# A state-space layer on one core: weights in two load groups, other work between product and scan, and scalings moved in ScalarE's order

## The chip, the core and the metric

The kernel runs on one core of a Trainium2 chip. The metric is the device time of one execution in microseconds (us). A core has TensorE (PE, with its weight loads shown apart as PEld), VectorE (DVE), ScalarE (ACT), GpSimd (POOL) and SyncE (SP), which here only starts DMAs. Each engine runs its own instructions in order, and they meet through semaphores.

## What is computed

The input is 64 sequences of 750 frames by 64 features. The reference, cut to what matters:

```
h  = spliced frames @ weight.T + bias          # 64 x 250 tokens x 128
x  = layernorm(h)                              # z in the kernel
out = 0.5 * (mamba_f(x) + flip(mamba_b(flip(x))))
h  = h + layernorm(out + x) * ln_g + ln_b
h  = h + layernorm(h)                          # the last block adds nothing within a width of 128

mamba(x):  xi, z = split(x @ in_proj)          # 256 channels each
           xc    = silu(conv4(xi) + conv_b)
           dt, B, C = split(xc @ x_proj)       # rank 8, 16 states, 16 states
           delta = softplus(dt @ dt_w + dt_b);  A = -exp(A_log)
           h_t   = exp(delta_t * A) * h_(t-1) + delta_t * B_t * xc_t     # 256 x 16 states
           y     = (sum over states of h_t * C_t + xc * D) * silu(z);  return y @ out_proj
```

(The last block's one-hot parts lie past the 128 columns, so of it only the layernorm is added.)

## The kernel before, in words

The 64 sequences are cut into 32 chunks of two (500 tokens). A chunk goes through two phases, d = 0 (forward) and d = 1 (backward), so `PHASES` is 64. A phase has 16 units k, one for each pair of states r = k // 2 and half of the channels. A unit n works on a tile of 128 channels by 1000 (two states, 500 steps):

- ACT, `decay(n)`: two exponentials write `da` (L679), three units ahead of the scan.
- PE, `fill_g(n)`: writes B, spread over the channels, into the PSUM tile `g_ps[n % 2]`, once scan n - 2 has left it. For the pairs r in `TURNED` (2, 4, 6, 7) the eight scalings `make_w` of ACT (L625) have made u times B already (`w`), and PE transposes it into `g_ps` (L333).
- DVE, `times_b(n)`: for the other four pairs a product u times `g_ps`, in place (L910).
- DVE, `scan(n)`: the recurrence, h from `da` and `g_ps` (L923).
- POOL, `times_c(n)`: h times C (L824), where the loop's unit k runs `times_c(n - 1)`.
- PE, `add_up(n - 3)`: transposes and sums it into `y_ps` (L333).

Between these stand the steps of the next phase: the convolution (L366), `silus` (L573) and the gate's matmuls and silus (L375, L580) at k = 4, x_proj, dt_proj, softplus at k = 7, the product u = delta * xc on POOL (`make_u`, L801, units 9 and 10) and its transposes and copies (`turn_u`, `ut_copy`, L612, units 12 and 13). Further there are the steps of the last phase (`gated`, L936, units 10 and 11) and of the chunk before: out projection (`out_proj`, L428, copied out by `out_half`, L643) in units 13 and 15 of d = 0; adding z (`add_z`, L829), statistics (L896, L900), `power` (the inverse root on POOL, L772 to L779), `residual` (three products and sums on POOL, L834 to L838) and a second round of statistics in d = 1. All is ordered by hand: constants at the top of the file, such as `STATS_Q = (1, 7)`, give a phase and a unit, and the table `W_ACT` gives for each turned pair how many scalings ACT makes in which unit. Nothing is reordered when the kernel is built. The matmul results of all steps but `g_ps` and `y_ps` go through two PSUM banks `m_ps` in turn; a step may write a bank only when the step two before it has been copied out.

Ahead of the loops stands a setup: SP issues all weight loads, all on the semaphore `loaded`; DVE multiplies convolution taps and input weights (`convw`), ACT and DVE make A = -exp(A_log) (`a_neg`), and the first chunk's front part is done with nothing beside it.

Of the kernel before, what the change touches and what calls it, by code (L numbers as in the profile page):

```python
# [44 lines left out]
STATS_Z, POW_Z, NORM_Z = (0, 1), (0, 3), (0, 7)  # L45
ADD_Z, STATS_Q, POW_Q, NORM_Q = (1, 6), (1, 7), (1, 8), (1, 9)
# [4 lines left out]
W_ACT = {2: [(-2, 4), (-1, 4)], 4: [(0, 2), (1, 2), (2, 2), (3, 2)], 6: [(6, 3), (7, 2), (8, 3)], 7: [(9, 3), (10, 3), (11, 2)]}  # L51
# [83 lines left out]
def audio_tower_kernel(nc, x_t, tok_w, tok_b, dirs, ln_g, ln_b, eye, eye3, minus_eye, out):  # L135


    with ExitStack() as ctx:
# [64 lines left out]
        loaded = sem("loaded")  # L203
# [65 lines left out]
        def _(sp):  # L269
# [3 lines left out]
            for dst, src in loads:  # L273
                sp.dma_start(dst, src).then_inc(loaded, 16)
# [29 lines left out]
            sp.wait_ge(setup_dve, SETUP_DVE)  # L304
# [19 lines left out]
        def _(pe):  # L324
# [148 lines left out]
            pe.wait_ge(loaded, LOADED)  # L473
            pe.wait_ge(setup_dve, SETUP_DVE)
# [62 lines left out]
        def _(act):  # L537
# [169 lines left out]
            for m in range(PHASES):  # L707
                i, d = divmod(m, 2)
                front = m + 1 < PHASES
                for k in range(UNITS):  # L710
# [33 lines left out]
                    for op in w_ops(W_ACT, m, k):  # L744
                        make_w(*op)
# [140 lines left out]
        def _(dve):  # L886
# [64 lines left out]
            dve.wait_ge(setup_act, 1)  # L951
            dve.tensor_scalar(a_neg[:], a_neg[:], -1.0, None, ALU.mult).then_inc(setup_dve, 1)

            for m in range(PHASES):
                i, d = divmod(m, 2)
                for k in range(UNITS):
                    n = UNITS * m + k
                    if m > 0 and k in (GATED0, GATED1):
# [70 lines left out]
```

## Time and profile before

| | |
|---|---|
| time, 3 runs | 3254.13 us median (3252.90 to 3254.91) |
| span of the profiled execution | 3253.7 us |
| DVE busy | 3007.5 us, 92% |
| ACT busy | 3002.9 us, 92% |
| POOL busy | 2947.8 us, 91% |
| PE busy | 2942.6 us, 90%, mean granted clock 0.959 |
| HBM | 88 GB/s over the span |

The profiled execution's time is its span, 3253.7 us, which lies within the runs; no other time is known for it. All four engines are busy nine tenths of the span, so the shares do not tell which one sets the time: that is read from who waits, and where. The kernel repeats every chunk, 98.9 us in the middle of the span. In the rows below a phase d = 1 runs to 1038.5 us, and a phase d = 0 from 1038.5 to 1087.8 us.

### The profile page before, as it was taken

How to read it: one execution, taken by the hardware profiler on the slowest of the kernel's cores; microseconds unless marked ns; L12 is line 12 of the kernel's file. 1: busy time of each engine (PE TensorE's matmuls, PEld its weight loads, DVE VectorE, ACT ScalarE, POOL GpSimd, SP SyncE). 2: the span in 40 equal slices, each digit the busy share in tenths (PEclk: the TensorE clock that was granted, in tenths of full speed). 3: DMA queues.
4: the chain of work that ended last, by engine and by line, in shares of the span. 5: the costliest groups of instructions: out<-in, count | busy, mean ns of one | idle time of the engine just before them, and what ended most of it. 6: DMA issues, size and time to landing. Idle time of an engine off the chain costs nothing.

```text
span 3253.7 us, 53223 instructions
## 1 busy us (share of the span) xinstructions
PE 2942.6 (90%) x18304; PEld 2247.0 (69%) x18304; DVE 3007.5 (92%) x2453; ACT 3002.9 (92%) x5633; POOL 2947.8 (91%) x1829
## 2 busy tenths in 40 slices
PE   6899999999999999999999999999999999999985
PEld 3677767767767767767777677677677676776774
DVE  4999999999999999999999999999999999999995
ACT  5999999999999999999999999999999999999984
POOL 3899999999999999999999999999999999999996
PEclk9999999999999999999999999999999999999998
DMA  2223222222322232222232222332222322322221
GB/s 83 94 78 100 94 86 95 84 94 92 96 86 91 83 98 91 92 92 91 84 98 91 91 92 78 96 97 92 92 91 79 101 93 90 92 83 92 90 84 44
DMA packets 102208, 290.53 MB, mean 89 GB/s; under 512 B 11371, under 2 KB 36150, under 8 KB 101942
## 3 DMA queue, kind: packets, MB, share of 16 engines
q1 hardware_dynamic: 101942, 287.12, 27.5%
q8 instruction: 150, 2.46, 0.3%
q14 instruction: 116, 0.95, 0.1%
HBM read 276.84 MB, written 10.24 MB: 88 GB/s over the span
## 4 chain that ended last, share of the span: by engine, by line
PE 47%; ACT 24%; DVE 14%; issue 11%; POOL 2%; SPq 0%; DVEq 0%; DMA 0%; ACTq 0%; POOLq 0%
PE y_ps L333 14%; ACT da L679 9%; PE g_ps L333 8%; PE m_ps L366 7%; DVE hc L923 7%; ACT w L625 6%; DVE g_ps L910 5%; PE m_ps L375 4%; PE m_ps L428 4%; ACT L666 3%; PE m_ps L382 2%; PE m_ps L343 2%; PE m_ps L389 2%; PE m_ps L333 2%; PE g_ps L452 2%
## 5 line engine op out<-in xcount | busy, mean ns | idle before, releaser
L824 POOL TENSOR_TENSOR hc<-hc,c_all 128x1000 f32<-128x1000 f32 x1024 | 2349.1, 2314 | 215.3 <-DVE hc L923 204.3
L923 DVE TENSOR_TENSOR_SCAN hc<-da,g_ps 128x1000 f32<-128x1000 f32 x1024 | 2244.9, 2225 | 133.6 <-PE g_ps L333 64.5
L679 ACT ACTIVATE da<-delta,a_neg 128x498 f32<-128x498 f32 x2048 | 1331.4, 699 | 5.4 <-DVE hc L923 4.6
L333 PEld LDWEIGHTS y_ps<-ident,hc 128*125 128x125 f32 x8192 | 1057.0, 196 | 270.6 <-issue 181.5
L333 PE MATMUL y_ps<-ident,hc 128*125 128x128 f32 x8192 | 1125.1, 282 | 17.2 <-POOL hc L824 16.2
L625 ACT ACTIVATE w<-ut,bt 125x256 f32<-125x256 f32 x2048 | 892.1, 496 | 0.4
L333 PE MATMUL g_ps<-ident,w 125*128 125x125 f32 x4096 | 572.6, 285 | 226.0 <-DVE hc L923 217.4
L333 PEld LDWEIGHTS g_ps<-ident,w 125*128 125x128 f32 x4096 | 468.3, 147 | 273.7 <-DVE hc L923 255.2
L910 DVE TENSOR_TENSOR g_ps<-u,g_ps 128x1000 f32<-128x1000 f32 x512 | 608.6, 1189 | 43.6 <-PE g_ps L453 43.6
L366 PE MATMUL m_ps<-zt,convw 128*128 128x500 f32 x1024 | 473.2, 584 | 0.9 <-ACT zt L562 0.9
L366 PEld LDWEIGHTS m_ps<-zt,convw 128*128 128x128 f32 x1024 | 189.0, 190 | 152.0 <-issue 122.0
L666 ACT ACT_TABLE_LOAD x191 | 245.1, 1283 | 3.4
L452 PE MATMUL g_ps<-dbl,pick 96*128 96x500 bf16 x512 | 198.6, 388 | 7.6 <-DVE hc L923 7.6
L453 PE MATMUL g_ps<-dbl,pick 96*128 96x500 bf16 x512 | 196.1, 383 | 0.0
L801 POOL TENSOR_TENSOR u<-delta,xc 128x500 f32<-128x500 f32 x128 | 159.3, 1245 | 19.4 <-ACT delta L598 19.4
L580 ACT ACTIVATE gate<-m_ps 128x500 f32<-128x500 f32 x128 | 75.2, 588 | 74.9 <-PE m_ps L375 74.9
L389 PE MATMUL m_ps<-dbl,dtw 8*128 8x500 f32 x256 | 132.3, 622 | 0.2 <-ACT bt L606 0.2
L428 PEld LDWEIGHTS m_ps<-outw,yg 128*125 128x125 f32 x1024 | 119.0, 187 | 15.7 <-ACT ut L612 9.4
L428 PE MATMUL m_ps<-outw,yg 128*125 128x128 f32 x1024 | 124.0, 274 | 6.3 <-ACT ut L612 5.2
L412 PE MATMUL m_ps<-xc,skipw 128*128 128x500 f32 x256 | 129.4, 587 | 0.0
L375 PE MATMUL m_ps<-zt,inw 128*128 128x500 f32 x256 | 122.3, 598 | 7.3 <-ACT xc L573 7.3
L612 ACT ACTIVATE ut<-m_ps 125x512 f32<-125x512 f32 x128 | 75.3, 589 | 50.2 <-PE m_ps L333 50.2
(58 smaller groups left out, 2202.3 us busy)
## 6 DMA issues: line engine op xcount, KB each, us to landing
c_all<-c_rows SPq DMA_DIRECT2D x512, 500.0 KB, 3.6
xin<-x_t SPq DMA_DIRECT2D x32, 375.0 KB, 7.5
out<-out_sb SPq DMA_DIRECT2D x32, 250.0 KB
c_rows<-dbl SPq DMA_DIRECT2D x64, 31.2 KB, 1.6
c_all<-f_conv_w SPq DMA_DIRECT2D x1, 512.0 KB
c_all<-b_conv_w SPq DMA_DIRECT2D x1, 512.0 KB
hc<-f_in_w SPq DMA_DIRECT2D x1, 128.0 KB
inw<-f_in_w SPq DMA_DIRECT2D x1, 128.0 KB
```

The costliest lines, as they stand in the source:

```text
L333: return pe.matmul(dst, src, ident[0:rows, 0:rows], start=first, stop=last, is_transpose=True, skip_group_check=True)
L366: mm = pe.matmul(columns(m), convw[d][:, k, db * 128:(db + 1) * 128], moving, start=k == 0, stop=k == TAPS - 1)
L375: pe.matmul(columns(m), inw[d][:, db * 128:(db + 1) * 128], moving, start=True, stop=True).then_inc(job_filled, 1)
L389: pe.matmul(m[:, 0:TC], dtw[DT0:XR, p % 2, db * 128:(db + 1) * 128], dbl[p % 2][DT0:XR, :], start=True, stop=True).then_inc(job_filled, 1)
L428: mm = pe.matmul(m[0:TP, j * DM:(j + 1) * DM], yg[n // 2][:, n % 2, at:at + TP], outw[:, n // 2, n % 2, :], start=n == 0, stop=n == 3)
L452: pe.matmul(g[:, LEAD:BANK], pick[:, 2 * r, :], upper(dbl[p % 2][0:K2, :]), start=True, stop=True)
L625: op = act.activation(w[w_index(p, r) % WRING][:, e, j, :], ut[p % 2][:, j, :], ACT.Copy, scale=bt[p % 2][:, j, 2 * r + e:2 * r + e + 1])
L666: act.add_instruction(mybir.InstLoadActFuncSet(name=nc.get_next_instruction_name(), act_func_set_id=which, ins=[], outs=[]))
L679: op = act.activation(states(da[n % RING])[j].rearrange("p (s t) -> p s t", s=SC)[:, :, 1:T], steps, ACT.Exp, scale=a_neg[:, p % 2, db, 2 ...
L824: pool.tensor_tensor(hc, hc, c_all[:, pair % CRING].rearrange("p n t -> p (n t)"), ALU.mult).then_inc(hc_ready, 1)
L910: dve.tensor_tensor(g, u[p % 2][:, db, :].unsqueeze(1).broadcast_to([128, 2, TC]), g, ALU.mult).then_inc(dbx_ready, 1)
L923: dve.tensor_tensor_scan(h[n % HRING][:], da[n % RING][:], across(g_ps[n % 2]), 0.0, ALU.mult, ALU.add).then_inc(scanned, 1)
```

## The change

Four edits. Setup: the loads go on two semaphores, one for each direction; setup work for d = 1 is waited for later; exp and negation of A are split by direction; in the first chunk POOL splits `dbl` before it makes u, and PE's first `fill_g` stands ahead of the first `turn_u`. Loop on DVE: in a unit the product comes first, then `gated` or two of the three statistics, then the scan; `STATS_Z` moves from behind scan 1 to just before scan 2, `ADD_Z` from unit 6 to 4, and `STATS_Q` stays in unit 7 but now before its scan. Loop on ACT: two scalings of pair 4 move from unit 3 to unit 4, between `silus` and `gates`; in other units the scalings stand ahead of the copies instead of behind them; the scalings of pair 7 go from 3, 3, 2 in units 9 to 11 to 2, 2, 2, 2 in units 9 to 12.

```
-STATS_Z, POW_Z, NORM_Z = (0, 1), (0, 3), (0, 7)
-ADD_Z, STATS_Q, POW_Q, NORM_Q = (1, 6), (1, 7), (1, 8), (1, 9)
+STATS_Z, POW_Z, NORM_Z = (0, 2), (0, 4), (0, 7)
+ADD_Z, STATS_Q, POW_Q, NORM_Q = (1, 4), (1, 7), (1, 8), (1, 9)
-W_ACT = {2: [(-2, 4), (-1, 4)], 4: [(0, 2), (1, 2), (2, 2), (3, 2)], 6: [(6, 3), (7, 2), (8, 3)], 7: [(9, 3), (10, 3), (11, 2)]}
+W_ACT = {2: [(-2, 4), (-1, 4)], 4: [(0, 2), (1, 2), (2, 2), (4, 2)], 6: [(6, 3), (7, 2), (8, 3)], 7: [(9, 2), (10, 2), (11, 2), (12, 2)]}
...
+        SETUP_FIRST = 1 + 1 + RING
+        SETUP_DIR = TAPS + 2 + 1
+        SETUP_F = SETUP_FIRST + 1 + SETUP_DIR
+        SETUP_W = SETUP_F + TAPS + 2
+        SETUP_DVE = SETUP_W + 1
...
-            pe.wait_ge(loaded, LOADED)
-            pe.wait_ge(setup_dve, SETUP_DVE)
+            pe.wait_ge(loaded[0], LOADED[0])
+            pe.wait_ge(setup_dve, SETUP_F)
...
+            fill_g(0)
             turn_u(0, 0)
             turn_u(0, 1)
             tokens(1)
-            fill_g(0)
+            pe.wait_ge(loaded[1], LOADED[1])
+            pe.wait_ge(setup_dve, SETUP_W)
...
-            act.wait_ge(loaded, LOADED)
-            act.activation(a_neg[:], a_neg[:], ACT.Exp).then_inc(setup_act, 1)
             act.wait_ge(setup_dve, 2)
             zt_copy(0)
+            act.wait_ge(loaded[0], LOADED[0])
+            act.activation(a_neg[:, 0], a_neg[:, 0], ACT.Exp).then_inc(setup_act, 1)
...
                         if k == GATES:
                             silus(m + 1)
+                            for op in w_ops(W_ACT, m, k):
+                                make_w(*op)
                             gates(m + 1, 0)
...
                         norm_z(i + 1)
+                    if k != GATES or not front:
+                        for op in w_ops(W_ACT, m, k):
+                            make_w(*op)
                     if front:
                         if k == UT0:
                             ut_copy(m + 1, 0)
...
-                    for op in w_ops(W_ACT, m, k):
-                        make_w(*op)
...
-            pool.wait_ge(loaded, LOADED)
...
+            split_mid(0)
+            split_low(0)
             make_u(0, 0)
             make_u(0, 1)
-            split_mid(0)
-            split_low(0)
...
+                    if (k // 2) not in TURNED:
+                        times_b(n)
                     if m > 0 and k in (GATED0, GATED1):
                         gated(m - 1, 0 if k == GATED0 else 1)
-                    if (k // 2) not in TURNED:
-                        times_b(n)
-                    scan(n)
                     if i + 1 < NCH and (d, k) == STATS_Z:
...
                     if i > 0 and (d, k) == STATS_Q:
...
                         statistics(1, s, i - 1)
+                    scan(n)
+                    if n == 1:
+                        negate_second()
                     if i > 0 and (d, k) == STATS_OUT:
```

The order of instructions at three places. First VectorE in phase d = 1 of the second chunk, unit 7 to the product of unit 10 (`hc` are the five scan tiles, `g_ps` the two PSUM tiles, `s` the sum that is normalised), before:

```order
L910 TENSOR_TENSOR g_ps1<-u1,g_ps1 128x1000
L923 SCALAR_TENSOR_TENSOR hc0<-da0,g_ps1 128x1000
L896 BN_STATS stats<-s 125x6 x4
L900 BN_AGGR meanvar<-stats 125x2 x4
L923 SCALAR_TENSOR_TENSOR hc1<-da1,g_ps0 128x1000
L923 SCALAR_TENSOR_TENSOR hc2<-da2,g_ps1 128x1000
L936 TENSOR_TENSOR yg0<-gate2,m_ps0 128x500
L910 TENSOR_TENSOR g_ps0<-u1,g_ps0 128x1000
```

and now:

```order
L926 TENSOR_TENSOR g_ps1<-u1,g_ps1 128x1000
L912 BN_STATS stats<-s 125x6 x4
L916 BN_AGGR meanvar<-stats 125x2 x4
L939 SCALAR_TENSOR_TENSOR hc0<-da0,g_ps1 128x1000
L939 SCALAR_TENSOR_TENSOR hc1<-da1,g_ps0 128x1000
L939 SCALAR_TENSOR_TENSOR hc2<-da2,g_ps1 128x1000
L926 TENSOR_TENSOR g_ps0<-u1,g_ps0 128x1000
L952 TENSOR_TENSOR yg0<-gate2,m_ps0 128x500
```

Scan 7 (of `hc0`) moved behind the eight instructions of the statistics; the gated product moved behind product 10.

Second, ScalarE in phase d = 0 of that chunk, from the scalings of unit 9 to the first copy of `ut` in unit 12 (`w2` holds pair 7, `da` are the decays), before:

```order
L625 ACTIVATE w2<-ut0,bt0 125x256 x3
L679 ACTIVATE da0<-delta0,a_neg 128x2x249 x2
L625 ACTIVATE w2<-ut0,bt0 125x256 x3
L679 ACTIVATE da1<-delta0,a_neg 128x2x249 x2
L562 ACTIVATE zt<-m_ps1 128x2x250
L625 ACTIVATE w2<-ut0,bt0 125x256 x2
L679 ACTIVATE da2<-delta0,a_neg 128x2x249 x2
L612 ACTIVATE ut1<-m_ps0 125x4x128
```

and now:

```order
L633 ACTIVATE w2<-ut0,bt0 125x256 x2
L689 ACTIVATE da0<-delta0,a_neg 128x2x249 x2
L633 ACTIVATE w2<-ut0,bt0 125x256 x2
L689 ACTIVATE da1<-delta0,a_neg 128x2x249 x2
L633 ACTIVATE w2<-ut0,bt0 125x256 x2
L570 ACTIVATE zt<-m_ps1 128x2x250
L689 ACTIVATE da2<-delta0,a_neg 128x2x249 x2
L633 ACTIVATE w2<-ut0,bt0 125x256 x2
L620 ACTIVATE ut1<-m_ps0 125x4x128
```

The eight scalings are the same, but the last two stand behind the decay of unit 15 now, just ahead of the copy of `ut`.

Third, TensorE in the setup, from dt_proj of the first phase on (`pick` spreads a row of B over the channels), before:

```order
L389 MATMUL m_ps1<-dbl0,dtw 128x500
L333 MATMUL m_ps0<-ident,u0 125x128 x4
L333 MATMUL m_ps1<-ident,u0 125x128 x4
L343 MATMUL m_ps0<-tokw,xin 125x128 x8
L452 MATMUL g_ps0<-dbl0,pick 128x500
L453 MATMUL g_ps0<-dbl0,pick 128x500
L452 MATMUL g_ps1<-dbl0,pick 128x500
```

and now:

```order
L395 MATMUL m_ps1<-dbl0,dtw 128x500
L458 MATMUL g_ps0<-dbl0,pick 128x500
L459 MATMUL g_ps0<-dbl0,pick 128x500
L339 MATMUL m_ps0<-ident,u0 125x128 x4
L339 MATMUL m_ps1<-ident,u0 125x128 x4
L349 MATMUL m_ps0<-tokw,xin 125x128 x8
L458 MATMUL g_ps1<-dbl0,pick 128x500
```

The tile for product 0 is filled ahead of the transposes of u and of the second chunk's tokens; the tile for product 1 still stands behind them.

## Rows read from the trace of the kernel before

**Rows 1.** The page's first part: busy time and share of each engine.

```profile
PE 2942.6 (90%) x18304; PEld 2247.0 (69%) x18304; DVE 3007.5 (92%) x2453; ACT 3002.9 (92%) x5633; POOL 2947.8 (91%) x1829
```

**Rows 2.** Total waits: engine, line, waited for, us, times, longest us.

```profile
DVE hc L923 <- PE g_ps L333: 64.5, 41, 1.9
DVE stats L896 <- POOL s L838: 29.0, 31, 7.7
```

**Rows 3.** VectorE's timeline, phase d = 1: start us, us, line, operation, [idle before].

```profile
1007.54 1.20 DVE L910 TENSOR_TENSOR g_ps<-u,g_ps 128x1000 f32<-128x1000 f32 x1 [0.48 <-PE g_ps L453]
...
1011.03 1.18 DVE L910 TENSOR_TENSOR g_ps<-u,g_ps 128x1000 f32<-128x1000 f32 x1
1012.34 2.24 DVE L923 TENSOR_TENSOR_SCAN hc<-da,g_ps 128x1000 f32<-128x1000 f32 x1
1014.50 0.85 DVE L896 BATCH_NORM_STATS2 stats<-s 125x6 f32<-125x128 f32 x4
...
1015.68 4.33 DVE L923 TENSOR_TENSOR_SCAN hc<-da,g_ps 128x1000 f32<-128x1000 f32 x2
...
1030.93 0.87 DVE L896 BATCH_NORM_STATS2 stats<-s 125x6 f32<-125x128 f32 x4 [0.70 <-POOL s L838]
...
1032.14 6.46 DVE L923 TENSOR_TENSOR_SCAN hc<-da,g_ps 128x1000 f32<-128x1000 f32 x3
```

**Rows 4.** The scans as one group: count, busy us, mean ns, idle before, releasers.

```profile
L923 DVE TENSOR_TENSOR_SCAN hc<-da,g_ps 128x1000 f32<-128x1000 f32 x1024 | 2244.9, 2225 | 133.6 <-PE g_ps L333 64.5 <-DVE g_ps L910 1.6 <-issue 0.3
```

**Rows 5.** GpSimd's timeline, phase d = 1.

```profile
1014.73 2.31 POOL L824 TENSOR_TENSOR hc<-hc,c_all 128x1000 f32<-128x1000 f32 x1 [0.19 <-DVE hc L923]
...
1029.62 1.27 POOL L838 TENSOR_TENSOR s<-s,h 125x512 f32<-125x512 f32 x1
```

**Rows 6.** VectorE's timeline, phase d = 0, scan 15.

```profile
1085.63 2.24 DVE L923 TENSOR_TENSOR_SCAN hc<-da,g_ps 128x1000 f32<-128x1000 f32 x1 [1.93 <-PE g_ps L333]
```

**Rows 7.** ScalarE's timeline, phase d = 0, units 11 and 12.

```profile
1079.07 0.89 ACT L625 ACTIVATE w<-ut,bt 125x256 f32<-125x256 f32 x2
1079.86 1.30 ACT L679 ACTIVATE da<-delta,a_neg 128x498 f32<-128x498 f32 x2
1081.07 0.57 ACT L612 ACTIVATE ut<-m_ps 125x512 f32<-125x512 f32 x1
```

**Rows 8.** TensorE's timeline, phase d = 0, units 13 and 14.

```profile
1080.10 1.04 PE L333 MATMUL g_ps<-ident,w 125*128 125x125 f32 x8 [0.34 <-ACT w L625]
1080.98 0.60 PE L333 MATMUL m_ps<-ident,u 128*125 128x128 f32 x4
1081.79 1.98 PE L428 MATMUL m_ps<-outw,yg 128*125 128x128 f32 x16 [0.20 <-ACT ut L612]
...
1084.48 1.02 PE L333 MATMUL g_ps<-ident,w 125*128 125x125 f32 x8
```

**Rows 9.** TensorE's timeline, phase d = 1, the gate's matmuls in unit 4.

```profile
1004.15 1.96 PE L375 MATMUL m_ps<-zt,inw 128*128 128x500 f32 x4 [0.23 <-ACT xc L573]
```

**Rows 10.** Timeline of all engines in the setup.

```profile
10.70 0.38 DVE L900 BATCH_NORM_AGGREGATE meanvar<-stats 125x2 f32<-125x6 f32 x4
...
17.17 1.26 POOL L772 TENSOR_SCALAR minus_mean<-meanvar 125x4 f32<-125x4 f32 x1 [16.35 <-DMA lnb<-ln_b]
...
20.00 1.48 POOL L779 TENSOR_TENSOR shift<-minus_mean,rstd 125x4 f32<-125x4 f32 x1
...
25.25 8.46 PE L366 MATMUL m_ps<-zt,convw 128*128 128x500 f32 x16 [0.95 <-ACT zt L562]
...
51.71 1.20 DVE L910 TENSOR_TENSOR g_ps<-u,g_ps 128x1000 f32<-128x1000 f32 x1 [28.18 <-PE g_ps L453]
...
56.46 2.24 DVE L923 TENSOR_TENSOR_SCAN hc<-da,g_ps 128x1000 f32<-128x1000 f32 x1
```

**Rows 11.** Busy us, instructions and clock in one stretch: PE, PEld, DVE, ACT, POOL, PEclk, DMA share, GB/s.

```profile
1026.00:1029.00 3.00, 1.81 (x9) 1.51 (x9) 3.00 (x2) 3.00 (x7) 2.92 (x3) 0.50 0.48 171
```

**Rows 12.** GpSimd's `shift` as one group.

```profile
L779 POOL TENSOR_TENSOR shift<-minus_mean,rstd 125x4 f32<-125x4 f32 x96 | 20.8, 216 | 5.0
```

More of the change, by code:

```diff
@@ L202, in audio_tower_kernel @@
         tokens_loaded = sem("tokens_loaded")
-        loaded = sem("loaded")
+        loaded = [sem(f"loaded{d}") for d in range(2)]
         setup_dve = sem("setup_dve")
@@ L239, in audio_tower_kernel @@
         first_loads = [(tokw[0:K2], tok_w.rearrange("h p n -> p h n")), (tokw[K2:K2 + 1, 1, :], tok_b), (ident[:], eye)]
-        loads = []
+        loads = [[], []]
         for d, (in_w, conv_w, conv_b, xproj_w, dt_w, dt_b, a_log, d_skip, out_w) in enumerate(dirs):
-            loads += [(xiw[d], in_w[:, 0:DI]), (inw[d][:], in_w[:, DI:2 * DI]), (cwb[:, d], conv_w.partition_broadcast(128)), (convb[:, d], conv_b),
+            loads[d] += [(xiw[d], in_w[:, 0:DI]), (inw[d][:], in_w[:, DI:2 * DI]), (cwb[:, d], conv_w.partition_broadcast(128)), (convb[:, d], conv_b),
                       (xpw[:, d], xproj_w), (dtw[DT0:XR, d], dt_w), (dtb[:, d], dt_b), (a_neg[:, d], a_log),
                       (dskip[:, d], d_skip), (outw[:, d], out_w)]
-        loads += [(eyes[:], eye3), (lng[:], ln_g.partition_broadcast(TP)), (lnb[:], ln_b.partition_broadcast(TP))]
-        LOADED = 16 * len(loads)
-        SETUP_DVE = 1 + RING + 1 + 1 + 2 * TAPS + 1 + 4
+        loads[0] += [(eyes[:], eye3)]
+        loads[1] += [(lng[:], ln_g.partition_broadcast(TP)), (lnb[:], ln_b.partition_broadcast(TP))]
+        LOADED = [16 * len(loads[d]) for d in range(2)]
+        SETUP_FIRST = 1 + 1 + RING
[3 more added lines that the diff above has]
+        SETUP_DVE = SETUP_W + 1
         def states(tile):
@@ L272, in _ @@
                 sp.dma_start(dst, src).then_inc(tokens_loaded, 16)
-            for dst, src in loads:
-                sp.dma_start(dst, src).then_inc(loaded, 16)
+            for d in range(2):
+                for dst, src in loads[d]:
+                    sp.dma_start(dst, src).then_inc(loaded[d], 16)
             def fetch(c):
@@ L303, in _ @@
             fetch(2)
-            sp.wait_ge(setup_dve, SETUP_DVE)
+            sp.wait_ge(setup_dve, SETUP_W)
             for pair in range(CRING):
@@ L674, in decay @@
                     wait_drained(act, "dt", p, db)
+                if n == UNITS:
+                    act.wait_ge(setup_dve, SETUP_DVE)
                 if n >= RING:
@@ L697, in _ @@
             load_set(EXP_SET)
-            act.wait_ge(setup_dve, SETUP_DVE)
+            act.wait_ge(setup_dve, SETUP_F)
             for n in range(DA_AHEAD):
                 decay(n)
+            act.wait_ge(loaded[1], LOADED[1])
+            act.activation(a_neg[:, 1], a_neg[:, 1], ACT.Exp).then_inc(setup_act, 1)
             ut_copy(0, 0)
@@ L831, in residual @@
             def residual(c):
+                if c == 0:
+                    pool.wait_ge(loaded[1], LOADED[1])
                 pool.wait_ge(q_ready, c + 1)
@@ L941, in _ @@
             statistics(0, h0[0], 0)
-            dve.wait_ge(loaded, LOADED)
+            dve.wait_ge(loaded[0], LOADED[0])
             dve.tensor_copy(pick[:], eyes[:, 0:NS].unsqueeze(2).broadcast_to([K2, NS, 128])).then_inc(setup_dve, 1)
             for d in range(2):
+                dve.wait_ge(loaded[d], LOADED[d])
                 for k in range(TAPS):
```

8 lines of the change are left out of this document (6 added, 2 removed).

## The prediction

> **What bounds the kernel now.** I read four views in this order. The busy shares come first, and they decide nothing: DVE, ACT, POOL and PE lie between 90% and 92% [rows 1]. Then the waits in total, for VectorE only: it waits for PE's filling of `g_ps` 41 times, mostly 1.93 us, and once a chunk for POOL's sum in front of the second statistics [rows 2]. Then VectorE's timeline over one chunk. It waits at three places in 98.9 us: place A, product 6 of d = 1, 0.48 us; place B, the statistics after scan 12 of d = 1, 0.70 us [rows 3]; place C, scan 15 of d = 0, 1.93 us [rows 6]. Between them it runs without a break. So VectorE sets the time from place to place, and at each place a chain through other engines ends last. What an edit is worth depends on which stretch it falls in, and on whether it moves the start of one of these chains. The last view is the timelines of POOL, ACT and PE ahead of the three places.
>
> **Between product and scan.** A scan that follows its own product starts 1.31 us after the product's start (1011.03, 1012.34), though the product lasts 1.18. Where the next instruction needs nothing of the last, it starts 0.08 before the recorded end: the scan at 1012.34 lasts 2.24, and the statistics begin at 1014.50 [rows 3]. So the dependence costs 1.31 - 1.10 = 0.21 us. The group agrees: of 133.6 us idle before scans only 66.4 have a releaser, and 67 over 512 products is 0.13 each, to which the 0.08 is added [rows 4]. With other work between, this is hidden. Each chunk has four gated products and two of the three statistics moved so (`STATS_OUT` stays), so VectorE alone would need 6 x 0.2 = 1.2 us less a chunk. The unknown is bounded by 0 (nothing is hidden) and 0.21; I take 0.20, since the gated product is far longer than the gap.
>
> The Trainium skill, "VectorE: DVE Perf Modes", section "The DRAIN you can't avoid", says that the next operation does not start until the pipe is empty and that a semaphore between two operations costs nothing extra; by it the six moves would save nothing. The 1.31 against 1.10 of this trace speaks against that for a product and its scan.
>
> **Place B, a loss of 0.98 us a chunk.** The statistics, which take 1.18 us (1014.50 to 1015.68) [rows 3], now stand ahead of scan 7, so scan 7 ends 1.18 - 0.20 = 0.98 later, counted from product 7. POOL waits for exactly this scan: `times_c` of unit 7 starts at 1014.73, after 0.19 idle, and from there POOL has no gap up to the end of its residual at 1029.62 + 1.27 = 1030.89 [rows 5]. Behind scan 7 are queued `times_c` 7, `split_low`, `power`, two more `times_c`, both `make_u` and the three residual steps. Their sum is 16.16 us. The statistics of unit 12 wait for this end. VectorE's own way from product 7 to that point shortens from 19.20 us (1011.03 to 1030.93, less 0.70) by three hidden gaps to 18.6, and does not matter: its wait becomes about 0.70 + 0.98 + 0.60 = 2.3 us. `ADD_Z` in unit 4 gives POOL no help here, since it already waits for scans 6 and 7. The place occurs in 30 chunks: 30 x 0.98 = +29.4 us. In the last chunk POOL has no front work and the wait is absent, so the three gaps save 0.6.
>
> **Place C, a loss of 0.63 us a chunk.** Scan 15 waits until 1085.63 [rows 6]. The chain that it waits for starts at scan 2 of d = 0, goes over PE (fill 4, convolution, fill 5, gate matmuls) to ACT, and ACT then has no idle time up to `ut_copy` at 1081.07 [rows 7]. The number of scalings ahead of that copy is unchanged, so the copy stays. But PE's fill 14 waits for the last scaling of pair 7. Before, this ended at 1079.96 and the fill began at 1080.10, after 0.34 of waiting [rows 8]. Now it stands behind the decay that takes 1.2 us (1079.86 to 1081.07) [rows 7]: the fill begins at 1081.30, 1.20 later. Queued behind it in PE's order are the transposes of u (0.88 for the fill from start to start, and 0.60 less the same overlap of 0.16 for these: 1.32), the out projection, which began at 1081.79, an `add_up`, and fill 15, which scan 15 waits for. The projection now begins at 82.62 instead, 0.83 later, and so does scan 15. The statistics of z, between product 2 and scan 2 now, let the chain start 0.20 earlier. Net +0.63. The gaps saved at units 10 and 11 fall into a wait that ends later anyway. 31 chunks have an out projection here: +19.5 us.
>
> **Place A, a gain of 0.23 us.** Two scalings leave unit 3, so `silus` start 0.8 earlier, and PE's gate matmuls in d = 1 lose their wait of 0.23 for `xc` [rows 9]; fill 6 behind them is what product 6 waits 0.48 for. 32 x 0.23 = -7.4. In d = 0 these matmuls do not wait for ACT, and nothing is gained there. The scalings between `silus` and `gates` do not fill an idle gap so much as they move within the work before it.
>
> **The setup, a gain of 8.9 us.** POOL's `power` no longer waits for the last load: it starts near 11.2, after the aggregate at 10.70 + 0.38, instead of 17.17. It ends with `shift`, which took 1.48 there beside VectorE's second `convw` [rows 10] and 0.22 on average [rows 12]; that `convw` now waits for ACT, so I take 0.2: z starts 7.3 earlier. The exponential and its negation now lie between `zt` and the convolution, about 0.6. The convolution starts 6.7 earlier than 25.25 (bounds 5.4 and 7.3). Then product 0, which stood waiting for `fill_g(0)` until 51.71, no longer waits behind tokens(1), but product 1 does: it takes that place, and scan 1 comes at about 53.0 instead of 56.46, 3.4 earlier [rows 10]. ACT's stream gains less, because its scalings of pair 2 still follow tokens(1); between 0 and 3.4 I take 2.2. The other new waits cost nothing: PE's wait for `loaded[1]` and `SETUP_W` (done near 21) and POOL's before its first residual lie long after the landing at 17.1; the second negation, 0.2 us after scan 1, is within the 2.2. SP's queue keeps its order, except that one small load goes ahead.
>
> **The sum** against the profiled execution: 3253.7 + 29.4 - 0.6 + 19.5 - 7.4 - 8.9 = 3285.7 us. The median of the runs is 0.4 above that span, which changes nothing; I say 3285.
>
> **Rivals.**
> - VectorE's own rate sets the period, and the chains at B and C have slack. Then 1.2 x 31 = 37 us go, with A's 7.4 and the setup's 8.9: 3200 us. It decides if POOL can take 1 us more before unit 12 and fill 14 is not what makes fill 15 late. For it: VectorE waits only 3.1 us of 98.9. Against it: both waits are there in every chunk [rows 2]. Chance 0.14.
> - Only B is as I say, and the late fill 14 is caught up by PE ahead of fill 15. Then C costs -0.2 instead of +0.63: 3285 - 31 x 0.83 = 3259 us. PE has 0.34 and 0.20 of idle there [rows 8], which is less than 1.2. Chance 0.12.
> - TensorE's clock. The granted clock fell to 0.50 (1.2 of 2.4 GHz) in the stretch 1026 to 1029, after PE had waited for scans [rows 11]. The longer wait for fill 14 could bring such a fall into units 13 and 14 of d = 0, where PE is the chain. With 3 us at half the speed that is 1.5 us in 31 chunks, 47 more: 3332. Between nothing and this. Chance 0.08.
> - Nothing is hidden between product and scan. Then B costs 1.18 and C 0.83: 12 us more, 3297. Chance 0.08.
>
> **How the numbers follow.** My case has 0.58, with a range of its own from 3270 to 3296 (setup 5.4 to 10.7, gaps 0.15 to 0.21, B and C each 0.2 either way). A difference under 0.2%, 6.5 us, can't be told from no change here. Slower than 3260.6: my case, the clock, no hiding: 0.74. The case at 3259 is within 0.2%: 0.11. Faster: 0.15. The range of 8 in 10 runs from 3240 to 3300: it leaves out the case at 3200 and most of the clock's.
>
> **What would show it.** B right: the statistics after scan 12 wait about 2.3 us for POOL's residual in each chunk, 70 us in total. C right: PE's fill 14 waits about 1.5 us for `w`, and VectorE waits at scan 14 as well as at scan 15. A right: no wait of the gate matmuls for `xc` in d = 1. Hiding right: 1.1 us from a product's start to what follows it. Setup right: convolution at 18.5, first scan well before 46. The period from chunk to chunk should be 100.3 us. A period under 98.9 would prove my main case wrong, and a wait at B under 1 us would name the step.

## The result and the profile after

| | before | after |
|---|---|---|
| time, median of 4 runs | 3253.52 us (3252.39 to 3254.91) | 3299.76 us (3297.99 to 3300.39) |
| ratio, 95% interval | | 1.014 (1.0127 to 1.0152) |
| span of the profiled execution | 3253.7 us | 3298.2 us |
| mean granted clock of TensorE | 0.959 | 0.966 |

The change makes the kernel 1.4% slower. The forecast was 3285 us with a range of 3240 to 3300; the time lies 15 us above the forecast and 0.2 us inside the range. The page's first part after, to be held against [rows 1]:

```profile
PE 2939.4 (89%) x18304; PEld 2245.8 (68%) x18304; DVE 2993.4 (91%) x2454; ACT 3012.6 (91%) x5634; POOL 2944.9 (89%) x1829
```

Busy times changed by less than 15 us in any engine: the work is the same and the waits are what grew. The total waits of VectorE after (engine, line, waited for, us, times, longest us), which answer to [rows 2]:

```profile
DVE hc L939 <- PE g_ps L339: 125.0, 67, 3.3
DVE stats L912 <- POOL s L854: 74.9, 31, 7.7
...
DVE g_ps L926 <- PE g_ps L459: 7.8, 3, 5.6
```

The wait for the sum went from 29.0 to 74.9 us, that for the fills of `g_ps` from 64.5 to 125.0 us and from 41 to 67 times.

**Between product and scan, and place B.** VectorE's timeline after, phase d = 1 (start us, us, line, operation, [idle before]); [rows 3] are its counterpart:

```profile
1006.36 1.18 DVE L926 TENSOR_TENSOR g_ps<-u,g_ps 128x1000 f32<-128x1000 f32 x1
1007.68 6.49 DVE L939 TENSOR_TENSOR_SCAN hc<-da,g_ps 128x1000 f32<-128x1000 f32 x3
...
1017.65 1.18 DVE L926 TENSOR_TENSOR g_ps<-u,g_ps 128x1000 f32<-128x1000 f32 x1
1018.74 0.86 DVE L912 BATCH_NORM_STATS2 stats<-s 125x6 f32<-125x128 f32 x4
1019.64 0.38 DVE L916 BATCH_NORM_AGGREGATE meanvar<-stats 125x2 f32<-125x6 f32 x4
1019.93 6.46 DVE L939 TENSOR_TENSOR_SCAN hc<-da,g_ps 128x1000 f32<-128x1000 f32 x3
1026.31 1.18 DVE L926 TENSOR_TENSOR g_ps<-u,g_ps 128x1000 f32<-128x1000 f32 x1
1027.40 0.66 DVE L952 TENSOR_TENSOR yg<-gate,m_ps 128x500 f32<-128x500 f32 x1
...
1038.50 0.87 DVE L912 BATCH_NORM_STATS2 stats<-s 125x6 f32<-125x128 f32 x4 [2.34 <-POOL s L854]
```

A scan right behind its product starts 1.32 us after the product's start, other work starts 1.09 after it: 0.23 us is hidden. But the statistics of unit 12 now wait 2.34 us instead of 0.70. GpSimd's timeline shows the chain that they wait for:

```profile
1022.28 2.31 POOL L838 TENSOR_TENSOR hc<-hc,c_all 128x1000 f32<-128x1000 f32 x1 [0.91 <-DVE hc L939]
...
1037.18 1.28 POOL L854 TENSOR_TENSOR s<-s,h 125x512 f32<-125x512 f32 x1
```

Its `times_c` of unit 7 waited 0.91 us for scan 7, and 16.18 us after the start of that operation the residual ends, with no idle time of GpSimd between: the same 16.16 us as in [rows 5].

**Place C.** TensorE's timeline after, units 13 and 14 of d = 0, in two neighbouring chunks:

```profile
2098.72 1.04 PE L339 MATMUL g_ps<-ident,w 125*128 125x125 f32 x8 [1.97 <-ACT w L633]
2099.60 0.86 PE L339 MATMUL m_ps<-ident,u 128*125 128x128 f32 x4
2100.25 3.36 PE L434 MATMUL m_ps<-outw,yg 128*125 128x128 f32 x16
...
2200.31 1.05 PE L339 MATMUL g_ps<-ident,w 125*128 125x125 f32 x8 [1.98 <-ACT w L633]
2201.19 0.60 PE L339 MATMUL m_ps<-ident,u 128*125 128x128 f32 x4
2201.63 1.91 PE L434 MATMUL m_ps<-outw,yg 128*125 128x128 f32 x16
```

Fill 14 waits for the scaling in both, 1.97 us where [rows 8] have 0.34. In the first chunk the sixteen matmuls of the out projection take 3.36 us, in the second 1.91. The stretches of both (busy us and instructions of PE, PEld, DVE, ACT, POOL, then the granted clock):

```profile
2100.40:2103.40 3.00, 3.00 (x17) 3.00 (x16) 1.73 (x1) 0.60 (x1) 3.00 (x2) 0.53 0.08 27
2201.60:2203.40 1.80, 1.80 (x19) 1.80 (x19) 1.80 (x1) 0.83 (x2) 1.80 (x2) 1.00 0.44 136
```

TensorE ran at 1.2 of its 2.4 GHz through the first projection. VectorE, the same two chunks:

```profile
2099.89 2.24 DVE L939 TENSOR_TENSOR_SCAN hc<-da,g_ps 128x1000 f32<-128x1000 f32 x1 [1.33 <-PE g_ps L339]
2105.48 2.24 DVE L939 TENSOR_TENSOR_SCAN hc<-da,g_ps 128x1000 f32<-128x1000 f32 x1 [3.35 <-PE g_ps L339]
...
2201.49 2.24 DVE L939 TENSOR_TENSOR_SCAN hc<-da,g_ps 128x1000 f32<-128x1000 f32 x1 [1.34 <-PE g_ps L339]
2205.41 2.24 DVE L939 TENSOR_TENSOR_SCAN hc<-da,g_ps 128x1000 f32<-128x1000 f32 x1 [1.68 <-PE g_ps L339]
```

Scan 15 waits 3.35 us in the one and 1.68 in the other; [rows 6] have 1.93, and no wait at scan 14. Such a late scan 15 is in 16 of 29 chunks.

**Setup.** The timeline of all engines, against [rows 10]:

```profile
11.15 1.02 POOL L786 TENSOR_SCALAR minus_mean<-meanvar 125x4 f32<-125x4 f32 x1 [10.33 <-DVE meanvar L916]
13.74 0.20 POOL L793 TENSOR_TENSOR shift<-minus_mean,rstd 125x4 f32<-125x4 f32 x1
17.90 8.54 PE L372 MATMUL m_ps<-zt,convw 128*128 128x500 f32 x16 [1.12 <-DVE a_neg L970]
...
45.85 2.24 DVE L939 TENSOR_TENSOR_SCAN hc<-da,g_ps 128x1000 f32<-128x1000 f32 x1
```

The convolution starts 7.35 us earlier (25.25 to 17.90), and scan 1 10.6 earlier (56.46 to 45.85).

**Where the 44.5 us of span are.** I count a chunk from one statistics of unit 12 to the next. Before, an undisturbed chunk takes 98.95 us. After, it takes 99.93 without the slow projection and 101.6 with it. Over the first 29 chunks counted so (the last one is apart) the kernel needs 54.0 us more (2925.7 against 2871.7). Of this 29 x 0.98 = 28.4 are the longer chunk and 16 x 1.67 = 26.7 the slow projections, which leaves -1.1. The first point comes 5.7 us earlier, the last chunk takes 95.87 instead of 99.47, and the end is 0.2 shorter: 54.0 - 5.7 - 3.6 - 0.2 = 44.5.

### The profile page after: what moved, and what is told of

Its sections match the earlier page's. It is cut to its first block, busy times and chain, and to the rows that moved or that the text cites. A ratio compares the mean times of both kernels' runs of the same rounds, so it can differ in the third digit from the quotient of the medians.

```text
span 3298.2 us, 53227 instructions
## 1 busy us (share of the span) xinstructions
PE 2939.4 (89%) x18304; PEld 2245.8 (68%) x18304; DVE 2993.4 (91%) x2454; ACT 3012.6 (91%) x5634; POOL 2944.9 (89%) x1829
## 4 chain that ended last, share of the span: by engine, by line
DVE 26%; ACT 23%; PE 21%; issue 19%; POOL 11%; DVEq 0%; DMA 0%; POOLq 0%; ACTq 0%; SPq 0%
DVE hc L939 14%; DVE g_ps L926 9%; ACT da L689 9%; ACT w L633 6%; PE y_ps L339 5%; PE g_ps L339 5%; POOL hc L838 5%; ACT L674 4%; PE m_ps L434 3%; PE m_ps L372 3%; POOL u L815 2%; DVE stats L912 2%; PE m_ps L381 2%; PE m_ps L349 2%; ACT z L563 1%
## 5 line engine op out<-in xcount | busy, mean ns | idle before, releaser
L939 DVE TENSOR_TENSOR_SCAN hc<-da,g_ps 128x1000 f32<-128x1000 f32 x1024 | 2242.6, 2223 | 170.6 <-PE g_ps L339 125.0
L339 PEld LDWEIGHTS y_ps<-ident,hc 128*125 128x125 f32 x8192 | 1039.9, 193 | 317.8 <-issue 181.9
L339 PE MATMUL y_ps<-ident,hc 128*125 128x128 f32 x8192 | 1111.2, 280 | 61.8 <-POOL hc L838 61.2
L434 PEld LDWEIGHTS m_ps<-outw,yg 128*125 128x125 f32 x1024 | 142.9, 219 | 6.2 <-issue 1.3
L434 PE MATMUL m_ps<-outw,yg 128*125 128x128 f32 x1024 | 145.0, 304 | 1.1 <-DVE yg L952 1.1
L912 DVE BATCH_NORM_STATS2 stats<-s 125x6 f32<-125x128 f32 x256 | 55.5, 280 | 80.9 <-POOL s L854 74.9
```

The lines of the kernel that those rows point to most:

```text
L339: return pe.matmul(dst, src, ident[0:rows, 0:rows], start=first, stop=last, is_transpose=True, skip_group_check=True)
L434: mm = pe.matmul(m[0:TP, j * DM:(j + 1) * DM], yg[n // 2][:, n % 2, at:at + TP], outw[:, n // 2, n % 2, :], start=n == 0, stop=n == 3)
L939: dve.tensor_tensor_scan(h[n % HRING][:], da[n % RING][:], across(g_ps[n % 2]), 0.0, ALU.mult, ALU.add).then_inc(scanned, 1)
```

## Experiments

The ratios are to the kernel before, run on the same chip in the same batch, with the 95% interval. "Period" is the chunk as counted above.

**1. The setup alone.** The kernel before with the setup edits, and its own order in the loops.

> The kernel before with only the setup's edits (loads in two groups, fill_g(0) ahead of turn_u, split ahead of make_u). Theory: 3254 - 8.9 = 3245 us, though scan 1 comes 10.6 us earlier, since ACT's scalings of pair 2 still follow the second chunk's tokens. Rival: all of scan 1's lead is kept, 3243; or it is lost behind ACT in the first phase, 3247 to 3254.

Measured: 3243.61 us, ratio 0.9968 (0.9956 to 0.9981), span 3243.8, 9.9 below the span of before. The periods are those of before, 98.94 with waits of 0.70, 1.94 and 0.48 us. The medians are 9.7 us apart, so the setup is worth some 9.8 us, close to the 8.9 of the sum.

**2. The scalings of pair 4 alone.** The kernel before with

```
-4: [(0, 2), (1, 2), (2, 2), (3, 2)]
+4: [(0, 2), (1, 2), (2, 2), (4, 2)]
...
                             silus(m + 1)
+                            for op in w_ops(W_ACT, m, k):
+                                make_w(*op)
                             gates(m + 1, 0)
```

> The kernel before with only the two scalings of pair 4 moved from unit 3 to between silus and gates. Theory: silus come 0.8 us earlier, the gate's matmuls lose their wait of 0.23 us in d = 1, and product 6's wait of 0.48 us goes wholly, 32 x 0.48 = 15 us, 3239 us. Rival (my forecast's term): 32 x 0.23 = 7.4, 3246 us, with 0.25 us of wait left at product 6.

Measured: 3244.03 us, ratio 0.9971 (0.9960 to 0.9982), span 3244.5. Product 6 of d = 1 has no wait at all left. The period is 98.44 where nothing disturbs it, 0.50 less than 98.94: the whole wait of 0.48 goes, not the 0.23 that I took. That is so in 8 of 29 chunks. In the other 21 it is 98.7 to 99.3: there TensorE's clock is at half in units 7 and 8 of d = 0, VectorE waits 0.8 to 1.5 us for `g_ps` about 35 us into the chunk, and only part comes back at scan 15, which waits 0.96 instead of 1.94. So the gain is 9.2 us in all instead of 29 x 0.5 = 14.5.

**3. The gated product alone.** The kernel before with `times_b(n)` ahead of `gated`.

> The kernel before with only the gated product moved between product and scan in units 10 and 11. Theory: VectorE needs 0.2 us less in four places a chunk, but the places lie in front of the waits B (d = 1) and C (d = 0), which end when POOL and TensorE let them: time unchanged at 3254 within 2 us, waits 0.70 and 1.93 longer by 0.4 each. Rival: VectorE is the bound, 4 x 0.2 x 31 = 25 us go, 3229.

Measured: 3250.81 us, ratio 0.9995 (0.9986 to 1.0005), span 3253.1. The period stays at 98.95. In most of the first 17 chunks the wait at B grows from 0.70 to 1.15, the one at C from 1.93 to 2.11, and scan 14 waits 0.13. In the other 12 the clock is at half in units 7 and 8 of d = 1; the wait at B is 0.6 in most of them, and product 10 ahead of it waits 0.3, but the period is the same. So VectorE's four gaps of 0.2 us vanish, and what they save becomes waiting: VectorE's own rate is not what sets the period.

**4. Place B undone.** The changed kernel with the statistics of unit 7 behind scan 7 again.

```
-                    if i > 0 and (d, k) == STATS_Q:
-                        ...
                     scan(n)
                     if n == 1:
                         negate_second()
+                    if i > 0 and (d, k) == STATS_Q:
+                        ...
```

> The changed kernel with only the statistics of unit 7 back behind scan 7 (ADD_Z stays in unit 4). Theory: scan 7 ends 0.98 us earlier and with it POOL's chain to the residual, 30 times: 3298 - 29 = 3269 us, wait before the second statistics 1.3 to 1.4 instead of 2.34 us. Rival: POOL's chain starts elsewhere (u of unit 9, or normalisation by ACT), the wait stays at 2.3 and the time at 3298. The phase against the clock's falls may shift either by 8 us.

Measured: 3242.89 us, ratio 0.9971 (0.9960 to 0.9982), span 3240.9. VectorE's timeline, one chunk:

```profile
1021.07 0.87 DVE L912 BATCH_NORM_STATS2 stats<-s 125x6 f32<-125x128 f32 x4 [1.16 <-POOL s L854]
...
1056.40 4.36 DVE L939 TENSOR_TENSOR_SCAN hc<-da,g_ps 128x1000 f32<-128x1000 f32 x2 [1.58 <-PE g_ps L339]
...
1076.29 2.24 DVE L939 TENSOR_TENSOR_SCAN hc<-da,g_ps 128x1000 f32<-128x1000 f32 x1 [1.46 <-PE g_ps L339]
```

The wait at B falls from 2.34 to 1.16, and the period from 99.93 to 98.98, 0.95 less, where the sum had 0.98. But the kernel gained 57 us, not 29: the period of 101.6 is gone as well. TensorE's out projection as one group (count, busy us, mean ns, idle before), first of the changed kernel and then of this one:

```profile
L434 PE MATMUL m_ps<-outw,yg 128*125 128x128 f32 x1024 | 145.0, 304 | 1.1 <-DVE yg L952 1.1
```

```profile
L434 PE MATMUL m_ps<-outw,yg 128*125 128x128 f32 x1024 | 122.2, 273 | 1.0 <-DVE yg L952 1.0
```

The 22.8 us between them are the slow projections. The order around the projection is the same in both kernels, and in 18 of 29 chunks fill 14 waits the same 1.97 us here and no slow projection follows; only what lies half a chunk before it differs. So the fall of the clock is not fixed by the order at its place, nor by this idle time alone.

**5. Place C undone.** The changed kernel with pair 7 back at `[(9, 3), (10, 3), (11, 2)]`.

> The changed kernel (3298 us) with pair 7's scalings back at 3, 3, 2 in units 9 to 11. Theory: the last scaling behind the decay of unit 15 delays fill 14, which costs 0.72 us a chunk at scan 15 (31 chunks, 22 us) and leaves TensorE idle for 1.97 us, after which its clock falls in the out projection in 16 chunks (1.67 us each, 27 us). Both go: 3249 us, the wait at scan 14 gone. Rival: the clock falls there whatever the scalings do, as the waits of units 12 and 13 remain: only the 22 us go, 3276.

Measured: 3250.91 us, ratio 0.9993 (0.9984 to 1.0002), span 3249.6. B waits 2.33 us, scan 14 does not wait, scan 15 2.36. The period is 99.15, so C cost 0.78 us; the sum had 0.83 for the projection's delay, less 0.20 from the earlier start of the chain. The kernel gained 48.6 us of span, and not 29 x 0.78 = 23, because the slow projections are gone here too: it takes 1.91 or 1.98 us in every chunk. The theory's 3249 came. As one group:

```profile
L434 PE MATMUL m_ps<-outw,yg 128*125 128x128 f32 x1024 | 123.9, 274 | 17.0 <-ACT ut L620 16.0 <-DVE yg L952 1.0
```

In 9 of the 29 chunks the period is 99.4 to 100.0 instead; in eight of them the clock is at half in units 7 and 8 of a phase.

**6. Both undone.** What is left of the change is the setup, the gated products and the statistics of z behind their product, `ADD_Z` in unit 4, pair 4, and the scalings ahead of the copies.

> The changed kernel with both undone: pair 7 at 3, 3, 2 and the statistics behind scan 7. Theory: what is left are the good parts: setup -8.9, place A -0.48 x 32 = -15, the chain of place C starts 0.20 earlier x 31 = -6: 3254 - 30 = 3223 us. Rival, that the hidden gaps or the other moves cost something too: 3254 less the setup's 9 at best, 3245 or more.

Measured: 3222.52 us, ratio 0.9908 (0.9892 to 0.9925), span 3219.6. The period is 98.2 where nothing disturbs it (up to 98.85 elsewhere), and 99.93 - 0.95 - 0.78 = 98.20: the two costs add. This version beats both kernels.

**7. Is it idle time that lets the clock fall?** The changed kernel with sixteen more transposes in unit 12 of d = 0.

```
+                times = 5 if db == 0 and p % 2 == 1 and p > 1 else 1
-                for j in range(NT):
+                for j in list(range(NT)) * times:
                     mm = turned(m[0:TP, j * 128:(j + 1) * 128], ...)
```

> The changed kernel; in unit 12 of phases d = 0 from the second chunk on, TensorE makes the four transposes of u five times instead of once (the same values to the same place), 1.8 us more work inside its idle time of 1.97 us before fill 14. Theory (the clock falls because of this idle time): the out projection stays at full clock in every chunk, scan 15 waits 1.7 instead of 3.35 in the 16 chunks, 3298 - 27 = 3271 us. Rival (the clock falls for earlier idle time or the falls only move to other places): 3298, or slower by the 1.8 us where it is not hidden.

Measured: 3296.57 us, ratio 1.0135 (1.0120 to 1.0150), span 3296.4: no gain. Yet the projection is at full speed everywhere (122.2 us for the group). But 15 of 29 chunks take 101.1 to 102.1 us. In each of these, and in none of the others, the clock falls in units 7 and 8 of d = 0. The same stretch in two neighbouring chunks, a slow one and a fast one:

```profile
1271.50:1274.50 3.00, 3.00 (x17) 3.00 (x16) 2.02 (x2) 2.95 (x5) 3.00 (x3) 0.50 0.42 155
1372.70:1375.70 3.00, 3.00 (x27) 2.80 (x26) 3.00 (x2) 2.95 (x5) 3.00 (x3) 1.00 0.49 176
```

VectorE is late into unit 12 in the slow one, and the filler no longer lies in a gap. TensorE and ScalarE there, the filler and the copy that waits for it:

```profile
1287.37 2.35 PE L339 MATMUL m_ps<-ident,u 128*125 128x128 f32 x20
...
1289.76 0.60 ACT L621 ACTIVATE ut<-m_ps 125x512 f32<-125x512 f32 x1 [0.75 <-PE m_ps L339]
1290.25 1.30 ACT L690 ACTIVATE da<-delta,a_neg 128x498 f32<-128x498 f32 x2
```

The filler holds the copy of `ut` for 0.75 us, the decay behind it is late, and scan 14 waits 0.93 for it. So this filler had a price of its own where the clock fell ahead of it. How large it is, experiment 8 lets one estimate.

**8. The gap itself filled.** The changed kernel with seven matmuls into `g_ps` ahead of fill 14, which overwrites them.

```
+                if k == 14 and p % 2 == 0 and p > 1:
+                    for j in range(7):
+                        pe.matmul(g[:, LEAD:BANK], pick[:, 0, :], upper(dbl[p % 2][0:K2, :]), start=True, stop=True)
```

> The changed kernel with seven extra matmuls (B spread into g_ps, then overwritten) in TensorE's idle time before fill 14 of d=0, from some 0.2 us after the end of scan 12 to just before the last scaling of pair 7; nothing else waits for them. The fillers of the earlier run (16 extra transposes of u in unit 12) delayed ScalarE's copy of ut by 0.75 us in half of the chunks, and so cost time of their own; these don't. Theory: the idle time of 1.97 us before fill 14 is what lets TensorE's clock fall to half in the out projection in 16 of 29 chunks; with the gap filled the projection takes 1.91 us in every chunk, all periods are 99.93, and 16 x 1.67 = 27 us go: about 3272 us. Rival: the falls come from the whole of TensorE's idle time and where the period puts them, and move to another place where TensorE is the chain: 3285 to 3300 us, with projections of 1.91 us or of 3.4 us.

Measured: 3293.88 us, ratio 1.0125 (1.0108 to 1.0141), span 3291.9. The time is the rival's. TensorE's timeline with the gap filled:

```profile
2090.18 1.71 PE L447 MATMUL g_ps<-dbl,pick 96*128 96x500 bf16 x7
2092.23 1.07 PE L339 MATMUL g_ps<-ident,w 125*128 125x125 f32 x8 [0.34 <-ACT w L636]
2093.14 0.60 PE L339 MATMUL m_ps<-ident,u 128*125 128x128 f32 x4
2093.58 1.91 PE L434 MATMUL m_ps<-outw,yg 128*125 128x128 f32 x16
```

The clock over a stretch of units 7 and 8 in two neighbouring chunks, the same place in each:

```profile
2076.00:2079.00 3.00, 3.00 (x24) 2.49 (x23) 3.00 (x2) 2.96 (x5) 3.00 (x3) 1.00 0.08 28
2176.00:2179.00 3.00, 3.00 (x18) 3.00 (x17) 2.07 (x2) 2.97 (x4) 3.00 (x3) 0.59 0.21 71
```

The projection is at full speed in every chunk, so the idle time ahead of it was needed for the clock to fall there. But in 14 of 29 chunks the clock now falls in units 7 and 8, and these take 100.9 to 101.6 us against 99.85.

That is not the price of these falls alone. The changed kernel has a fall in units 7 and 8 in five of its chunks, and they take 99.9 to 100.1 us, no more than its other chunks with a fast projection. One of them, from 535.55 us on, with the clock and fill 14:

```profile
567.30:570.30 3.00, 3.00 (x15) 3.00 (x15) 2.01 (x1) 2.97 (x5) 3.00 (x3) 0.50 0.44 171
585.68 1.04 PE L339 MATMUL g_ps<-ident,w 125*128 125x125 f32 x8 [0.31 <-ACT w L633]
```

A chunk of the kernel with the gap filled, from 633.63 us on, with the same fall:

```profile
666.50:669.50 3.00, 3.00 (x16) 3.00 (x15) 2.41 (x2) 2.97 (x4) 3.00 (x3) 0.50 0.40 140
683.28 1.71 PE L447 MATMUL g_ps<-dbl,pick 96*128 96x500 bf16 x7
684.83 1.02 PE L339 MATMUL g_ps<-ident,w 125*128 125x125 f32 x8
```

Fill 14 comes 50.13 us into the chunk in the first and 51.20 in the second, 1.07 later, and the period is 1.0 longer (99.93 and 100.94). The last scaling of pair 7 ends at 49.98 in both. After such a fall VectorE and TensorE are late, the scaling is already there, and the seven matmuls have no gap to lie in. An estimate from this: the matmuls cost 14 x 1.07 = 15 us. In ten of the 14 chunks ScalarE's last scaling is another 0.5 us late, and there the clock also fell in the last units of d = 1: 5 us. Of the 27 us of slow projections that leaves 7, and the span fell by 6.3. So the filler itself took most of the gain. By the same comparison fill 14 is 1.27 us late in the chunks of 101.15 us in experiment 7, some 19 us in all.

**9. The third statistics later.** The changed kernel with `STATS_OUT, POW_OUT = (1, 13), (1, 14)` instead of 12 and 13.

> The changed kernel (3298) with the second statistics a unit later, behind scan 13, and their power on POOL in unit 14. Theory: scan 13 (2.16 us) covers the wait of 2.34 us at place B: 30 x 2.1 = 65 us less of wait there, of which place C, whose chain starts at scan 2 behind it, keeps the full gain: 3298 - 65 = 3233 us. Rival: POOL is then late itself (its products for scans 10 to 12 stand behind the residual, and TensorE's add_up waits for them), and only part goes, 3260 or more.

Measured: 3348.2 us, ratio 1.0292 (1.0277 to 1.0308), span 3346.4. The theory failed by 115 us. The wait at B is down to 0.2 us, but ScalarE now stands where VectorE stood (ScalarE's and VectorE's timelines, the end of d = 1 and the start of d = 0):

```profile
1470.67 1.65 ACT L668 ACTIVATE out_sb<-s,shift,gain 125x128 f32<-125x128 f32 x4 [2.76 <-POOL shift L793]
...
1483.73 1.96 PE L381 MATMUL m_ps<-zt,inw 128*128 128x500 f32 x4 [1.82 <-ACT xc L581]
...
1487.11 1.20 DVE L926 TENSOR_TENSOR g_ps<-u,g_ps 128x1000 f32<-128x1000 f32 x1 [2.08 <-PE g_ps L459]
```

ScalarE's last normalisation waits 2.76 us for GpSimd's `shift`, in order, with all decays and `silus` of the next phase behind it; TensorE's gate matmuls then wait for `xc`, and product 6 waits 2.08 us. In 13 of 29 chunks it waits 3.7 to 3.8: there the gate matmuls run at half the clock and take up to 3.63 us instead of 1.96. I had named only who waits for the statistics, and not who waits for the step after them.

**10. The waiting step moved away.** The kernel of experiment 6, with the third statistics later as in 9, and the last normalisation and store in units 1 and 2 of the next chunk.

```
+RESIDUAL, STATS_OUT, POW_OUT, NORM_OUT, STORE = (1, 10), (1, 13), (1, 14), (0, 1), (0, 2)
...
-                    if i > 0 and (d, k) == NORM_OUT:
-                        norm_out(i - 1)
+                    if i > 1 and (d, k) == NORM_OUT:
+                        norm_out(i - 2)
```

> The changed kernel with both removed moves undone (statistics of unit 7 behind scan 7; pair 7 back at 3, 3, 2), the third statistics and their power one unit later (units 13 and 14), and the last normalisation of ScalarE in unit 1 of the next chunk instead of unit 15. Theory: the loss with the late statistics alone (3348) came from ScalarE, which stood 2.8 us behind power in unit 15 with everything for the next phase queued behind it. With the normalisation moved away that wait has no one behind it, and the wait at B (1.14 us a chunk) is gone: the period falls from 98.2 to between 97.1 and 98.0, 3190 to 3215 us. Rival: the loss came from POOL itself, whose power now stands later in front of times_c; then moving the normalisation doesn't help and the time is 3300 or more, with waits of POOL or for it in units 0 to 4. Second rival: norm_out in unit 1 delays ScalarE ahead of unit 4 just as much: about 3222 or a little more, with a wait for xc.

Measured: 3198.08 us, ratio 0.9830 (0.9815 to 0.9844), span 3196.1, within the theory's 3190 to 3215 and 24 us below experiment 6. VectorE's waits in total:

```profile
DVE hc L941 <- PE g_ps L340: 77.9, 75, 2.4
...
DVE stats L914 <- POOL s L856: 7.7, 1, 7.7
```

The wait at B is gone in every chunk but for the one at the kernel's end (before: 31 of them). The period is 96.94 us in nine chunks and 97.2 to 98.25 in the other 20. In 18 of these the clock is at half either in units 7 and 8 of d = 0 or in units 14 and 15 of d = 1, and VectorE waits for `g_ps` there. This is the best version found: 1.7% faster than before. The late statistics on experiment 6 without the moved normalisation were not run.

**11. The out projection one unit earlier.** The kernel of experiment 6 with `TAIL0 = (0, 12)`.

> The changed kernel with both moves undone, and the first half of the out projection in unit 12 of d=0 instead of 13. Theory: the wait of 2.35 us at scan 15 ends on TensorE, where the projection's 1.98 us stand ahead of fills 14 and 15; one unit earlier they stand ahead of fill 13, which has slack, and the wait shrinks to 0.4 to 1.2 us: period 96.5 to 97.5, 3165 to 3195 us, if the stretch between place A and B's chain gains nothing else. Rival: the chain behind scan 15 is ScalarE's copy of ut, for which the transposes and then the fill stand late anyway; then the wait stays near 2 us and the time at 3215 to 3225.

Measured: 3251.61 us, ratio 0.9994 (0.9985 to 1.0003), span 3256.5. The theory failed: scan 15 does not wait any more, but scan 14 does, 2.8 to 5.5 us in 27 of 29 chunks, more than the 2.35 that went. TensorE's timeline:

```profile
1070.11 3.75 PE L434 MATMUL m_ps<-outw,yg 128*125 128x128 f32 x16 [1.65 <-ACT zt L570]
```

The clock over the projection:

```profile
1070.20:1073.60 3.40, 3.40 (x16) 3.40 (x17) 0.96 (x1) 1.45 (x3) 3.40 (x3) 0.50 0.46 149
```

In these 27 the projection waits 1.65 us for its PSUM bank, which the copy of `zt` on ScalarE empties. In 12 of them it then runs at half the clock, as here, and scan 14 waits 4.3 or 5.5 us; in the others it takes 1.98 us, and scan 14 waits 2.8.

**12. Both of the last two.**

> Both of the edits of the two kernels before (third statistics, power and last normalisation later; projection half one unit earlier). Theory: places B and C lie in different stretches of VectorE's timeline, so the gains add: 3222 minus the gain of each, about 3150 to 3185. Rival: one of them makes the other's place worse; then no better than the better of the two.

Measured: 3240.37 us, ratio 0.9958 (0.9941 to 0.9974). The rival holds: the early projection costs 42 us on top of experiment 10, and it cost 29 on top of experiment 6.

## Why the prediction was nearly right, and where it was wrong

- **Between product and scan: right.** 0.20 taken; 1.32 against 1.09 us measured. The Trainium skill, "VectorE: DVE Perf Modes", section "The DRAIN you can't avoid", says that the next operation starts only when the pipe is empty, with an exception for one that is not held, and that a semaphore between two copies costs nothing extra. The trace agrees with the exception: the independent operation started 0.09 us before the recorded end of the product. The dependent one started 0.14 behind it, so for this pair the wait did cost something. The rival "nothing is hidden" (3297) came close to the time for the wrong reason.
- **B, +0.98 a chunk: right.** The wait was to be 2.3 and is 2.34; undoing it gave 0.95 a chunk.
- **C, +0.63: right in mechanism, and by the chain's steps in size.** Undoing pair 7 gave 0.78 where the step said 0.83. Waits at scans 14 and 15 came as described. Fill 14 waits 1.97 us and not 1.5. The rival that only B counts falls with this.
- **A, -0.23: mis-sized.** The step took the wait of the gate matmuls for `xc`, 0.23 [rows 9], for what product 6 gets back. Experiment 2 showed 0.50: the product's whole wait of 0.48 [rows 3]. That is 32 x 0.25 = 8 us more gain than in the sum, where no fall of the clock takes part of it back. I had read what the chain's middle waited for, and the end of it was the number that counts.
- **Setup, -8.9: right.** Experiment 1: 9.8. The convolution came 7.35 earlier (6.7 taken, upper bound 7.3).
- **VectorE's own rate: excluded** by experiment 3, where 0.8 us a chunk saved on VectorE moved nothing.
- **TensorE's clock: the failed step.** "Between nothing and this. Chance 0.08" was the wrong weight. The mechanism, the place (units 13 and 14 of d = 0) and the price (1.5 us; 1.67 measured) were as in the rival, in 16 chunks of 29: 27 us. It did not replace the main case but came on top of it, so as an exclusive rival it was also the wrong form; a part of it belonged into the sum. The longer wait for fill 14, the rival's cause, was needed (experiments 5 and 8: without it no projection is slow) but not enough (experiment 4: with it in 18 chunks, none is slow). The period of an undisturbed chunk is 99.93, forecast 100.3.
- **The sum.** In the 29 chunks, 29 x (0.98 + 0.63 - 0.23) = 40.0 us were forecast, 28.4 came, and the clock added 26.7. The last chunk's -3.6 (forecast -0.6) comes mostly from waits: VectorE's waits in that stretch fell from 4.8 to 2.4 us. Before, the clock was at half there in units 7 and 8 and in units 12 to 14 of d = 0, and after it was not. The missing term (+27) and those that came out lower (-12 and -3) partly cancel, and none of this was foreseen. The time lies outside the main case's own range, 3270 to 3296; that it fell just inside 3240 to 3300 is luck.

## What to carry to other kernels

When work is slid into a gap of one engine, ask who waits for the instruction that it now stands ahead of: 0.2 us were hidden on VectorE here, and 0.98 lost on GpSimd's chain. When a step is moved later, follow its last consumer too, as an engine that waits in order holds back everything queued behind it; with that consumer moved past the work that others need, and both costly moves undone, the same late statistics gave the best version, 24 us below the one without them. In a kernel whose tensor engine now and then runs at half its clock, price an added idle gap with and without a fall of the clock in what follows it, and put part of it into the sum. And when work is put into a gap to keep the clock up, ask what it costs in the rounds in which the gap is not there.

## What the runs showed of the hardware

TensorE's clock falls are not tied to a place in the code. The same order of instructions ran its projection in 1.91 us in one chunk and in 3.36 in the next, after the same idle time of 1.97 to 1.98 us; with a chunk of 98.98 us instead of 99.93 it did so in no chunk, though 18 had this idle time; and with the gap filled the projection was never slow, and the clock fell in units 7 and 8 in 14 of 29 chunks instead of 5. The Trainium skill, "TensorE: Matmul & The Clock Gate", section "What's actually happening", says that the clock is set by how busy the engine has been recently, over a window that runs freely and is not reset when a kernel starts; the alternation from chunk to chunk in these traces agrees with that, and no run here isolates it. The mean clock hides what a fall costs: it is 0.959 before and 0.966 after, though the kernel after loses 27 us more to projections at 1.2 GHz. A fall costs where TensorE is the chain: in units 13 and 14 it cost 1.67 us, and in units 7 and 8 of the changed kernel nothing (99.9 to 100.1 us a chunk). Both fillers had a cost of their own; by the estimate of experiment 8 one without it would keep some 20 of the 27 us, but no run shows that.
